# Head masks of the keys on two engines, with a new order of the interleaved streams

## The edit

VectorE writes masks 0 and 1 of the four; ScalarE writes masks 2 and 3, as a new piece of its program behind the value rows. The scores wait for both. All four order strings are new.

```diff
 ORDER = {
     "vector": (
-        "dddddddddddddddddddddddddddddaddddadaaaaaaaaadaabbaaaababbbbbbbbaaabababbaaabbaaaabaaaababbabaab"
+        "dddddddddddddddddddddddddddddaddddadaaaaaaaaadaaabaaaaabbbbbbbaaaabbbabaaabaabbaabaabaaabaaaaabb"
...
     "scalar": (
-        "dddddddaaaaaaaaaaaaaaabaababbababaaabbabbbbbabbaaababbaabbaabaaababbbbbbbabbabbaaababbbaaaaaaaaa"
+        "dddddddaaaaaaaaaaaaaaaabaabababaababaabbabbaaabababbabbaabbbaaaabbbbbabaaaabaaaabaaabaaaabbaaabb"
...
-        qk_mm=8, q0=4, rope_mm=4, rope_cos=4, rope_sin=4, rope_sum=4, q1=4, keys=2,
+        qk_mm=8, q0=4, rope_mm=4, rope_cos=4, rope_sin=4, rope_sum=4, q1=4, keys=4,
...
         def spread_keys(c, it, l):
             yield
             wait(v, c, it, *(("rope_sum", 4) if l == 0 else ("q1", 4)))
-            for o in range(QH):
+            for o in range(QH // 2):
                 kd = v.tensor_scalar(c.kd[:, :, :, o, :].rearrange("p f i t -> p (f i) t"),
...
+        def spread_keys(c, it, l):
+            yield
+            if l == 0:
+                wait(a, c, it, "rope_sum", 4)
+            else:
+                wait(a, c, it, "q1", 4)
+            for o in range(QH // 2, QH):
+                kd = a.activation(c.kd[:, :, :, o, :].rearrange("p f i t -> p (f i) t"),
+                                  c.rn[:, 2:4, :].rearrange("p f (i t) -> p (f i) t", i=NI), ACT.Copy,
+                                  scale=k.head_mask[:, o:o + 1])
+            kd.then_inc(c.sem["keys"], 1)
...
                 yield from value_rows(c, it, l)
+                yield from spread_keys(c, it, l)
                 return
...
-                wait(t, c, it, "keys", l + 1)
+                wait(t, c, it, "keys", 2 * l + 2)
```

More of the change, by code:

```diff
@@ L91 @@
     "vector": (
-        "dddddddddddddddddddddddddddddaddddadaaaaaaaaadaabbaaaababbbbbbbbaaabababbaaabbaaaabaaaababbabaab"
[L93 to L96, removed]
+        "dddddddddddddddddddddddddddddaddddadaaaaaaaadaaabaaaaabbbbbbbaaaabbbabaaabaabbaabaabaaabaaaaaabb"
@@ L97 @@
+        "bbbaaabaabbaabbbabbbaabaababbbbbabbaaaaaaaabaaabaabaabbabbaaabababbbabaabaaaabbbbbabbababbababba"
+        "abbaaababbbbbbbababbabbababbbababbbabbbaaaaaabaabaaaaaabababaaabbaaabaaababbbabaaabaaaabababbbab"
+        "bababaabaabaabbbbababbbabaabaabbbbabbbaaabababbbabbbbbbaaaaaaaaabbababbaabbaabbbbabbaaabcaabbbbb"
+        "babbababaabaababaacababaabcaaabbabbcbcbbbbbbbabbacbbbbbbbabbcccaaababbacbbbbaaababbbbacccccccccc"
         "bccccccccccc"),
     "gpsimd": (
-        "ddddddddddddddddddddddadddaaadabbabbbbababaaaaaaababbaabbbbbbababbaaaaaaabbababbbbbabbaaaaaaabab"
@@ L100 @@
-        "abbbbbbabbababcccccccccccccccccccccccccccccaccaccbccbccccccccccccc"),
+        "ddddddddddddddddddddddaddadaaadbabbbbaabbaaaabaaabaaabbbbbbbbabababaaaaaaaabbbbbbbababaaabbaaaaa"
+        "bbabbbbbbababbcccccccccccccccccccccccccccccacccccbabcccccccccccccc"),
     "scalar": (
-        "dddddddaaaaaaaaaaaaaaabaababbababaaabbabbbbbabbaaababbaabbaabaaababbbbbbbabbabbaaababbbaaaaaaaaa"
-        "aaabbabaabababbbabbbbbabaabaaaaabbaabaaaaabaabbaaabbaaabaabbabbabbbbaabbaabbbbbaabbaabbbaaaabbbb"
@@ L104 @@
[L104 to L107, removed]
-    "tensor": (
[L109 to L115, removed]
+        "dddddddaaaaaaaaaaaaaaaabaabababaababaabbabbaaabababbabbaabbbaaaabbbbbabaaaabaaaabaaabaaaabbaaabb"
@@ new lines @@
+        "aaabbabbababaaaaaaabbbbabbbaaabbaaaaabbaabaabbabbaaabbbaabbbabbabaaababbaabababbabaabbbabbbbbbbb"
+        "bbbbbbbabaaabaaabbbbaababaabbaaaabbbabaaaaaaababbbabbaaabbaabaabbbbbaaabbaaaaabbaabaaabbabaaabab"
+        "ababaabaabababababbaaaabbbbbbbbbbabbabaaabbabaaabbaaaaabaabaaabbabbaabbabbabbabbaaaaaaaabbababba"
+        "bbbbaabbbbbaaabbaabbbaaabbbabbaabaabbabbabbbcbaaababbbababababbbaaababbbbbbbbababbabbaaabbabbaab"
+        "bbbaaaaaababbabbbababbbbabababbbabbbabbbabbabacbbc"),
+    "tensor": (
+        "dddddddddddddddddddddddddddaaaaaaaaaaaaaaaaaaaaabaabababaaababbabbaabaabbbaaaabbabbaabbbaabbbbbb"
+        "bababbaaabbbabaaaaaabaaabaaabbbaaababaaabaaaabaaaaaababaababbaaaabaabbbbbaaabaaabaaabbaaabbabaab"
+        "ababaababbabaababbababbbbbbaaaaaababbaabbbbbbbbbbbbbbbbabbbabbbbababbbabbbbabbaaaaabbbbabbbaaaab"
+        "abaaaaaaababaaabababaaaababbbbabaabaaaaaabbababbaabbbaaabaaababaababaabababaaabaabababababbbaaaa"
+        "aaabbaabbbbbbbbbbaabbabbbbaabbbbabbabaababaabbbabaabbaababaaaaaaabbbabbbabaabbaaaaaaabaabaabbbaa"
+        "aaaabababbbbbaaabbbabbbaabbabababbabaababbbababbbababaaaabababbbbbbbbbaaabbaaaabbababbbbbbbbbaba"
+        "bbbbababbbabbaaabbbbabbabaabbaaaaabababbbcababbabbbabaabbbabbabaabbabababbbabbbababbbbabbabcbc"),
```

## What the kernel has to compute

```
q = proj(wq, bq); k = proj(wk, bk); v = proj(wv, bv)
q = _apply_rope(q, cos, sin); k = _apply_rope(k, cos, sin)      # first attention only
att = jnp.einsum('bhtd,bhsd->bhts', q, k) * (1.0 / np.sqrt(D))
att = jax.nn.softmax(jnp.where(causal, att, NEG_BIG), axis=-1)
y = jnp.einsum('bhts,bhsd->bhtd', att, v)
```

## Baseline

| | us |
|---|---|
| median of 3 runs | 1058.65 (1055.55 to 1063.25) |
| profiled execution, its own time | 1064.15 |
| its span | 1062.4 |

### Profiler output for the unedited kernel

The page is one execution under the profiler, slowest core; times in us unless marked ns, Lnnn a source line. Parts: engine busy times, 40 slices in busy tenths (PEclk is TensorE's granted clock), DMA queues, the critical chain, the costliest instruction groups (busy, mean ns, idle before and its releaser), DMA issues.

```text
span 1062.4 us, 18353 instructions
## 1 busy us (share of the span) xinstructions
PE 844.6 (79%) x6591; PEld 687.9 (65%) x6591; DVE 643.2 (61%) x1462; ACT 486.5 (46%) x1098; POOL 306.7 (29%) x374
## 2 busy tenths in 40 slices
PE   7695797678998678997868997677961798999990
PEld 5584565466776557775647775555741687999990
DVE  2588756874548685658675669787555232333334
ACT  1221445366546574747473654645520333444440
POOL 1344220102131102121001313012775353555540
PEclk9797896789889887999697998768975899999995
DMA  9631100000001000010000000000017885222227
GB/s 312 204 102 49 36 24 2 1 1 2 24 14 34 1 1 1 24 31 18 2 1 1 25 1 24 1 1 1 2 37 250 275 272 188 75 71 71 72 60 284
DMA packets 48564, 68.84 MB, mean 65 GB/s; under 512 B 9680, under 2 KB 37184, under 8 KB 48076
## 3 DMA queue, kind: packets, MB, share of 16 engines
q1 hardware_dynamic: 33949, 46.06, 13.6%
q0 software_dynamic: 6576, 13.79, 4.4%
q10 hardware_dynamic: 7950, 7.82, 2.3%
HBM read 50.67 MB, written 17.34 MB: 64 GB/s over the span
## 4 chain that ended last, share of the span: by engine, by line
PE 47%; DVE 20%; ACT 11%; POOL 7%; issue 6%; DMA 5%; ACTq 2%; SPq 0%; DVEq 0%; POOLq 0%
PE ps L1768 7%; PE ps L1781 7%; PE ps L1412 7%; PE ps L1492 4%; POOL tags_d L366 3%; PE ps L1509 3%; DMA mx<-xn_d,x_rows 3%; PE ps L1480 3%; ACT t_xh L1276 2%; ACTq L641 2%; PE ps L1467 2%; ACT t_region L1349 2%; ACT t_region L1353 2%; PE ps L1555 2%; PE ps L1445 2%
## 5 line engine op out<-in xcount | busy, mean ns | idle before, releaser
L1211 POOL TENSOR_TENSOR t_var<-t_mv,eps 99x3 f32<-99x3 f32 x32 | 7.0, 217 | 478.2 <-DVE t_mv L973 477.6
L1412 PE MATMUL ps<-t_xt,attn_w 128*128 128x296 f32 x384 | 120.4, 464 | 10.2 <-ACT t_region L1290 4.4
L1412 PEld LDWEIGHTS ps<-t_xt,attn_w 128*128 128x128 f32 x384 | 79.0, 215 | 40.5 <-issue 9.0
L1768 PE MATMUL ps<-mxt,mw 128*128 128x128 f32 x832 | 104.2, 280 | 0.0
L1768 PEld LDWEIGHTS ps<-mxt,mw 128*128 128x128 f32 x832 | 100.0, 197 | 0.1
L1781 PE MATMUL ps<-ew,mht 128*128 x416 | 98.4, 380 | 0.8 <-ACT mht L1803 0.8
L1492 PEld LDWEIGHTS ps<-t_v,t_pt 111*64 111x64 f32 (+1 forms) x1536 | 79.0, 136 | 21.6 <-issue 19.3
L1492 PE MATMUL ps<-t_v,t_pt 111*64 111x51 f32 (+3 forms) x1536 | 84.7, 225 | 4.2 <-ACT t_pt L1319 3.8
L1730 POOL DMA_INDIRECT weighted_d<-mo,to_rows x52 | 54.1, 1041 | 95.5 <-ACT mo L1811 93.2
L1803 ACT ACTIVATE mht<-ps,tile_b 128x128 f32<-128x128 f32 x208 | 59.2, 368 | 48.2 <-PE ps L1768 48.2
L1781 PEld LDWEIGHTS ps<-ew,mht 128*128 128x128 f32 x416 | 75.2, 191 | 9.0 <-issue 1.0
(11 more groups left out here) (249 smaller groups left out, 1793.2 us busy)
## 6 DMA issues: line engine op xcount, KB each, us to landing
ew<-in_W SPq DMA_DIRECT2D x32, 512.0 KB
x<-in_x SPq DMA_DIRECT2D x6, 1152.0 KB, 7.8
t_h_in<-tokens_d SPq DMA_DIRECT2D x8, 297.0 KB
xn_d<-t_xh SPq DMA_DIRECT2D x8, 297.0 KB
base<-base_d SPq DMA_DIRECT2D x1, 2368.0 KB, 12.5
ew<-weighted_d SPq DMA_DIRECT2D x8, 296.0 KB, 7.2
ew<-weighted_d ACTq DMA_DIRECT2D x8, 296.0 KB, 7.9
out<-base ACTq DMA_DIRECT2D x8, 296.0 KB, 6.9
```

Source lines behind the costliest of these rows:

```text
L1412: mm = t.matmul(c.ps[:, bank, 0:NT], w[:, which, i, P * f:P * f + P], c.xt[:, i, 0:NT], start=(i == 0), stop=(i == 1))
L1768: mm = t.matmul(c.ps[:, 1, P * m:P * m + P], c.w1[:, f, P * m:P * m + P], c.xt[:, f, :], start=(f == 0), stop=(f == 1))
```

## Measured

The edit cost 2.6% of the run time.

| | us |
|---|---|
| before, median of 4 runs | 1057.68 (1055.55 to 1063.25) |
| after, median of 4 runs | 1088.12 (1086.85 to 1089.72) |
| ratio | 1.0262, 95% interval 1.0235 to 1.0289 |
| span of the profiled execution after | 1087.9 |

The quotient of the two medians is 1.0288, inside the interval, so the loss is 28 to 30 us.

A forecast was written before the change was run, and what follows sets the result against it. TensorE was taken to bound the tower, though not alone, waiting on attention hand-overs. VectorE's 15 us relief, two thirds reaching TensorE, gave about 10 us, the new order zero: 1049 us, range 1032 to 1066 us.

The forecast's parts named there:

- the new order of the streams: In the tower, the new order was taken as one draw, zero on average, with a spread of 10 us.
- 15 us of relief for VectorE: Half of VectorE's 64 mask multiplies (30.3 us) move; about 10 us reaches TensorE through max, shift and division.
- The risk that the prediction named: ScalarE's masks behind its value rows: 16 exposed hand-overs, 1.8 us each, 29 us, 1078 us; slower by over 1%: 0.18.
- The duration of ScalarE's masks: ScalarE gains 32 copies of 592 elements, 0.7 to 0.9 us each, 26 us in all, mostly fitting into its gaps.
- The gain of 0.2 us from starting both pairs of masks together: Where VectorE and ScalarE start their masks together, the masks get shorter by about 0.2 us.
- Two readings of the profile before: ScalarE busy 90 to 94 of 160 us, VectorE 108 to 110; 2.4 of TensorE's 12.6 us wait ends with masks.

## Looking back

### Why the prediction was wrong

Forecast were 1049 us, a gain of about 10 us; measured were 1088.12 us against 1057.68.

- **The main cause of the slowdown is the new order of the streams.** The prediction had counted it as zero on average, with a spread of 10 us. With the new strings and all four masks left on VectorE, the kernel took 1082.15 us against 1060.24 us for the kernel before in the same runs, ratio 1.0211: some 22 of the 30 us, without a single mask on ScalarE. Of these, 13.6 us remain (1073.12 against 1059.55 us) when the scores read a constant tile, so that no mask is waited for in either order. This is the step that failed: a new static sequence was taken for noise around the old one, and it was a cost of its own.
- How the order costs time: TensorE's string reaches pieces for which the other engines' strings have not made the input yet. In one place of the kernel with the new order and all masks on VectorE, VectorE has 6 us of the other group's convolution ahead of masks whose data are there, while TensorE has their scores next and waits 6.15 us. Removing such waits mostly moves them: with the scores of the changed kernel read from the constant tile, 32 us of waits for masks went and the time fell by 4.5 us, to 1083.60 us. In the two kernels without any wait for masks and with none on ScalarE, the new order makes TensorE wait 8.6, 8.9 and 9.3 us longer ahead of its transposes of the values, of the normalised input and of the quantised input, and 8.4 us shorter ahead of those of the probabilities.
- **Moving two masks to ScalarE costs some 6 us more in the new order** (1082.15 to 1088.12 us; the intervals of the two ratios, 1.0180 to 1.0242 and 1.0235 to 1.0289, overlap a little, so this part is the least certain). With the constant tile in place of the masks the same move costs 10.5 us (1073.12 to 1083.60 us), and there the intervals are just apart. The prediction had it as a gain of 10 us: 15 us of relief for VectorE, two thirds of it reaching TensorE. This is the second step that failed. The multiplies took 14.6 us less of VectorE, and its busy time fell by 11.6 us. But its idle time ahead of the row maximum, the first step of the softmax, where it waits for scores, was 71.1 us, against 60.4 us with the same order and all masks on VectorE (34.5 us before). So about 10.7 us of the relief became idle time of an engine that already waited for TensorE at that point, and no run shows a part of it reaching TensorE.
- The sharing did not pay in any of the arrangements tried. With the old order and ScalarE's masks right behind its value rows, without a piece of their own, the kernel took 1102.29 us; with them ahead of the value rows 1078.47 us. So neither half of the change was good by itself, and the two don't add up: in the first of these arrangements the old order is slower than the changed kernel. The risk that the prediction named, ScalarE reaching its masks only behind the value rows, at 1.8 us for each of 16 hand-overs and 1078 us in all, was thus real but undersized: in the old order it was 2.6 us each, 42 us in all against 29 us. In the changed kernel the time went over that figure for another reason, the order.
- The duration of ScalarE's masks was right: 810 ns each and 23.9 us in all, against 0.7 to 0.9 us and 26 us.
- The gain of 0.2 us from starting both pairs of masks together did not come about in the one hand-over looked at in the changed kernel: VectorE's pair ended at 152.79 us and ScalarE's at 156.33 us.
- Two readings of the profile before were off, without weight for the sum. In the four stretches of the tower ScalarE is busy 86 to 94 of 160 us and VectorE 108 to 119, where the prediction had 90 to 94 and 108 to 110. And of TensorE's wait ahead of the scores it put only 2.4 us down to masks; another 6.4 us, listed as "issue", go as well when the scores read the constant tile. These 8.8 us were worth nothing: without them the kernel before took 1059.55 us, ratio 0.9985.

What stays open is why this order comes out worse on the chip, beyond the places named. The table changes of ScalarE, 16 in the tower against 12, explain about 2 us (an estimate, four loads at 0.55 us): with SiLU replaced by a copy and all 16 gone, the kernel with the new order and the masks on VectorE fell from 1082.15 to 1073.32 us, 0.55 us a load. All four strings changed at once, and which engine's string carries the rest was not tried.

### What to carry to other kernels

When a diff changes a static order together with an operation, the order is a change of its own: run the new order with the old work and the old order with the new work, as neither part shows itself in the sum. The parts need not add up: here the new order cost 22 us with the old work, and with the masks shared behind the value rows it was the faster one by 14 us. A long wait in the profile is not its price: remove it in one run and see whether the time falls or the wait turns up at the next hand-over. Before moving work off a busy engine, look at what that engine waits for right behind the work: if it waits there for the engine that sets the time, the relief can turn into idle time, as about 10.7 us did here.

### What the runs showed that was not expected

A load of ScalarE's table takes 1283 ns, and a whole switch from one activation to the next 1.31 us in the trace of the changed kernel. With the new order and all masks on VectorE, 16 switches fewer gave 8.8 us, 0.55 us each, so more than half of their time did not show in the time of the kernel. And waits of TensorE were worth less than they looked: the kernel before waited 8.8 us for masks ahead of its first scores, and without any such wait it took 1059.55 us, ratio 0.9985 (0.9962 to 1.0008). With the new order and all masks on VectorE, taking away 29.7 us of such waits gave 9.0 us (1082.15 to 1073.12 us).
